# A graph network in two layers: maxima of gathered rows half a step later, the dense layer, projection and attention a whole step later

## Chip, cores and metric

One Trainium2 chip, one of its cores. The metric is the device time of one execution, in microseconds (us).

## What is computed

The inputs are node features x (8 graphs, 2048 nodes, 256 features) and an adjacency matrix adj of zeros and ones (8 x 2048 x 2048, about 16 ones in a row). Cut to what matters:

```python
# layer 0
h = maximum(layernorm(x), 0)
vals, idx = top_k(where(adj != 0, -arange(N), -inf), 25)    # the first 25 neighbours of each node
feats = where(valid, h[idx], -inf)                          # gathered rows, 25 per node
agg = feats.max(axis=2)                                     # with 0 too, for nodes of at most 25 neighbours
x = x + relu(concat([h, agg]) @ W0 + b0)                    # the dense layer
# layer 1: attention over the same adjacency, 4 heads of 64
h = maximum(layernorm(x), 0)
hp = einsum('bnd,hde->bhne', h, W1)                         # the projection
w = leaky_relu(e_src[i] + e_dst[j]) where adj is 1, else -1e9
out = relu(softmax(w) @ hp + bias) + hp                     # then a layer norm per head, gamma, beta
x = x + out
```

## The kernel before

The nodes are cut into 128 tiles of 128 rows (16 tiles in a graph), and the attention into 128 units: a unit is one head for four tiles of a graph. One loop over steps (`for j in STEPS`, with i = j + 1) runs on every engine, each step divided into 16 slots (`for s in range(NT)`). The order of the work is written out by hand: each engine's loop says for every slot which stage of which tile or unit it does there. The engines meet only through semaphores, and every engine's and queue's instructions run in the order in which they were written.

What happens to tile k, by the step j in which it is done:

- Step k - 1 (tile i): the mask. SyncE (SP) has loaded the adjacency (load_adj, line 371, slots 4 and 8 of the step before), ScalarE makes a bf16 mask (line 1021), TensorE turns it (line 887), ScalarE copies it out (line 1031), and TensorE packs it into keys (group_bytes, line 900).
- Step k (tile i - 1): first_neighbours (line 536), in 21 pieces over slots 0 to 10. The last piece (line 577) writes the 25 row numbers of each node into idx. GpSimd (line 512) then issues 25 indirect DMAs, one row number of all 128 nodes each (line 524), into two tiles: gath[0] for the first 12, gath[1] for the other 13. Before each group it waits until VectorE has taken the maxima of that group of the tile before (`red_ok`, line 522). There is one buffer per group.
- Step k + 1 (tile i - 2): take_max (line 585) reduces each group in two halves of 128 features: group 0 in slots 5 and 6, group 1 in slots 13 and 14 (MAXES, line 786). At slot 15 whole_max (line 594) joins the two into agg.
- Step k + 2 (tile i - 3): the dense layer. TensorE turns hx and agg at slot 1 (line 870), ScalarE copies them at slot 3, TensorE multiplies at slot 5 (dense0, line 890), VectorE adds and normalises in slots 7 to 12 (residual_norm, line 598), TensorE turns and projects at slots 13 and 15 (project1, line 920). ScalarE copies the projection out at slot 0 of the next step (line 1047), and SP stores it (line 395).
- After the 16 tiles of a graph: factors (step 16b + FACTORS) and values (VALUES), which prepare the attention of graph b, and then its 16 units, one a step from EDGES on. In each slot of a unit ScalarE makes rb (line 1100), VectorE makes gt from it (line 709), and TensorE multiplies (line 953); unit_rows (line 719) finishes the unit over the next two steps.

So in most steps a unit of graph b - 1 runs beside a tile of a later graph; in the first 20 steps there are tiles alone, in the last 20 units alone. During the first 14 steps VectorE also normalises the features of the other graphs (norm_quarter, line 620), whose loads and stores SP issues (lines 457 and 462).

TensorE, ScalarE and SP have the same loop with the same offsets: `tile_at(i - 3)` for the dense layer and projection, `tile_at(i - 4)` for what follows them. SP loads hx (line 378) at slot 12, two steps before it is used; one of four buffers is free for it once x1 of the tile four earlier has been stored (store_x1, line 391, slot 7) and normalised.

The few lines that set the order of the gathers and their maxima:

```python
FACTORS, VALUES, EDGES = NT + 2, NT + 3, NT + 4
MAXES = {5: (0, 0), 6: (0, 1), 13: (1, 0), 14: (1, 1)}
if tile_at(i - 2) is not None and s in MAXES:
    take_max(i - 2, *MAXES[s])
if tile_at(i - 2) is not None and s == 15:
    whole_max(i - 2)
# GpSimd, tile k, group g
free(pool, red_ok, 2 * ((k - 1) * NR + g + 1) if k else 0)
```

Of the kernel before, what the change touches and what calls it, by code (L numbers as in the profile page):

```python
# [32 lines left out]
NT = N // P  # L33
# [16 lines left out]
NB = B * NT  # L50
UNITS = B * NQ * H
D, DR = 7, 4
AHEAD, BEHIND = 3, 2
FACTORS, VALUES, EDGES = NT + 2, NT + 3, NT + 4
VOFF = 5
# [39 lines left out]
def graph_layers(nc, x, adj, w0, b0, w1, a_src, a_dst, bias1, gamma1, beta1, c_ident, c_bits, c_base, c_bit, c_ofs, out):  # L95
    with ExitStack() as ctx:
# [187 lines left out]
        def tile_at(k):  # L284

            return k if 0 <= k < NB else None
# [60 lines left out]
        def whole_run(block):  # L347

            @block.sync
            def _(sp):  # L350
# [115 lines left out]
                for j in STEPS:  # L466
                    i = j + 1
                    for s in range(NT):
# [10 lines left out]
                        if j == -1 and s == 5:  # L479
                            load_weights()  # L480
                            sp.wait_ge(const_ok, 2)
                            sp.dma_start(table_g[:, N, :], zero_b).then_inc(zero_out, 16)
                        if s == 0 and tile_at(i - 4) is not None:
                            store_projected(i - 4)
                        if value_at(j, s, -3) is not None:
# [12 lines left out]
                        if s == 6 and v is not None and v % H == H - 1:  # L498
                            store_out(v // H)
                        if s == 7 and tile_at(i - 3) is not None:  # L500
                            store_x1(i - 3)
                        if s == 9 and u is not None and u % H == 0:
# [27 lines left out]
            def _(dve):  # L530
# [254 lines left out]
                NORM = {7: (0,), 8: (1,), 9: (2,), 11: (3,), 12: (4,)}  # L785
                MAXES = {5: (0, 0), 6: (0, 1), 13: (1, 0), 14: (1, 1)}
                def preamble():
# [38 lines left out]
                for j in STEPS:  # L826
                    i = j + 1
                    for s in range(NT):
# [17 lines left out]
                        for piece in NORM.get(s, ()):  # L846
                            if tile_at(i - 3) is not None:
                                residual_norm(i - 3, piece)
                        if tile_at(i - 1) is not None and tb is not None:
                            first_neighbours(i - 1, tb)  # L850
                        if u1 is not None and rb_ is not None:
                            unit_rows(u1, rb_)
                        if tile_at(i - 2) is not None and s in MAXES:
                            take_max(i - 2, *MAXES[s])
                        if tile_at(i - 2) is not None and s == 15:
                            whole_max(i - 2)
                        b = batch_at(j, FACTORS)
# [9 lines left out]
            def _(pe):  # L867
# [22 lines left out]
                def dense0(k):  # L890
                    pe.wait_ge(hT_ok, k + 1)

                    free(pe, x1_ok, k)
                    free(pe, bytes_ok, min(k + 3, NB))
                    o = kps[:, NG:2 * NG]
                    for i in range(4):
                        mm(o, hT[:, i, :], w0_sb[:, i, :], start=(i == 0), stop=False)  # L897
                    mm(o, ones[0:1, :], b0_sb[:], start=False, stop=True).then_inc(lin_ok, 1)

                def group_bytes(k):  # L900


                    pe.wait_ge(mT_ok, 2 * k + 2)
                    free(pe, x1_ok, k - 2)
                    free(pe, bytes_ok, k)
# [4 lines left out]
                def turn_h1(k):  # L910
                    pe.wait_ge(h1_ok, k + 1)
                    b = batch_at(k + 2, FACTORS)
                    if b is not None:
# [63 lines left out]
                for j in STEPS:  # L977
                    i = j + 1
                    for s in range(NT):
                        if s == 1 and tile_at(i - 3) is not None:  # L980
                            turn_activations(i - 3)
                        if s == 5 and tile_at(i) is not None:
                            turn_mask(i, 0)
                        if s == 5 and tile_at(i - 3) is not None:
                            if i == 3:
                                pe.wait_ge(weight_in, 16 * 9)
                            dense0(i - 3)
                        b = batch_at(j, FACTORS)
# [4 lines left out]
                        if s == 13 and tile_at(i) is not None:  # L993
                            group_bytes(i)
                        if s == 13 and tile_at(i - 3) is not None:
                            turn_h1(i - 3)
                        if s == 15 and tile_at(i - 3) is not None:
                            project1(i - 3)
                        u, t = masked_at(j, s)
# [7 lines left out]
            def _(act):  # L1007
# [114 lines left out]
                for j in STEPS:  # L1122
                    i = j + 1
                    for s in range(NT):
# [10 lines left out]
                        u0, u1, u2 = (unit_at(j - EDGES - d) for d in range(3))  # L1135
                        if s == 0 and tile_at(i - 4) is not None:
                            projected_out(i - 4)
                        if s in (3, 7) and tile_at(i) is not None:
                            make_mask(i, s // 7)
                        if s == 3 and tile_at(i - 3) is not None:  # L1140
                            activations_out(i - 3)
                        if s in (6, 10) and tile_at(i) is not None:
                            mask_out(i, s // 8)
                        b = batch_at(j, FACTORS)
                        if b is not None and s in (9, 10):
                            factors(b, s - 9)
                        if s == 10 and tile_at(i - 3) is not None:
                            root1(i - 3)
                        if s == 10 and u1 is not None and u1 < UNITS - NQ * H:
                            row_sums(u1)  # L1150
                        if s == 13 and u1 is not None:
                            row_squares(u1)
                        if s == 12 and tile_at(i - 3) is not None:
                            normalise(i - 3)
                        if s == 14 and tile_at(i - 3) is not None:
                            h1_out(i - 3)
                        u = masked_out_at(j, s)
# [222 lines left out]
```

## Time and profile before

| | |
|---|---|
| median of 3 runs | 5020.77 us (5017.56 to 5023.78) |
| the profiled execution | 5026.68 us, of which the span from its first to its last instruction is 5022.5 us |
| mean granted TensorE clock in it | 0.851 of full speed |
| busy: VectorE, TensorE, GpSimd, ScalarE | 82%, 69%, 62%, 58% of the span |
| DMA traffic | 901 MB, mean 179 GB/s |

How to read it: DVE is VectorE, PE is TensorE (PEld its weight loads), ACT is ScalarE, POOL is GpSimd, SP is SyncE. An engine's idle time is put down to what ended it. In a view of waits a row says: engine, line and tile that waited, `<-` what it waited for, then us in total, times, and the longest. For GpSimd "issue" is the time between two gathers in which it waited for nothing that the profile shows. A DMA that GpSimd issues lands later than its row ends; when VectorE waited for it, the start of VectorE's row tells when.

### The profile page before, as it was taken

To read this page: it belongs to the slowest core of one execution; us is meant where nothing else is said; L and a number is where in the kernel's file an instruction comes from. 1 tells how busy PE (TensorE), PEld (TensorE's weight loads), DVE (VectorE), ACT (ScalarE), POOL (GpSimd) and SP (SyncE) were. 2 spreads that over 40 slices of the span, in tenths; PEclk is the share of its full clock that TensorE was granted. 3 is DMA by queue.
4 is the path that set the end of the run, shared out by engine and by line. 5 is a ranking of instruction groups with operands and counts; after the bars stand their busy time and mean duration, and the time that the engine had idled before them with its cause. 6 is when DMAs were issued, how large, how long until landed. Compare 5 with 4: busy or idle time off the path is not lost. (4 is left out here: it accounts for less than half of the span.)

```text
span 5022.5 us, 142022 instructions
## 1 busy us (share of the span) xinstructions
PE 3457.1 (69%) x56348; PEld 3093.5 (62%) x56348; DVE 4116.7 (82%) x9952; ACT 2925.7 (58%) x7058; POOL 3131.2 (62%) x3204
## 2 busy tenths in 40 slices
PE   1223336777687777778587776777577776887898
PEld 0112126766576766677477766677577765776798
DVE  4666678888988889888988889888988888888666
ACT  3323225666666666666666666666666666665776
POOL 3556676776577766777677766767667766776000
PEclk9555558999799988999799987999799987988899
DMA  6677667777677776787677776777667776776221
GB/s 186 191 195 197 188 194 183 192 205 194 162 187 194 198 194 176 202 201 192 159 198 196 202 194 176 198 189 197 171 183 195 201 195 181 190 200 148 69 74 32
DMA packets 427900, 901.29 MB, mean 179 GB/s; under 512 B 77401, under 2 KB 242914, under 8 KB 427234
## 3 DMA queue, kind: packets, MB, share of 16 engines
q0 software_dynamic: 153600, 419.64, 39.3%
q1 hardware_dynamic: 273634, 472.57, 28.6%
q8 instruction: 444, 7.27, 0.6%
q14 instruction: 222, 1.82, 0.1%
HBM read 757.15 MB, written 134.75 MB: 178 GB/s over the span
## 5 line engine op out<-in xcount | busy, mean ns | idle before, releaser
L524 POOL DMA_INDIRECT gath<-table,idx x3200 | 3131.0, 978 | 1492.9 <-issue 944.4
L1100 ACT ACTIVATE rb<-srcb,kd 128x512 bf16<-128x512 f32 x2048 | 1430.5, 717 | 1237.5 <-DVE gt L709 1213.8
L953 PE MATMUL acc<-val,gt 128*128 128x130 bf16 x24576 | 1784.0, 234 | 143.7 <-DVE gt L709 128.9
L591 DVE TENSOR_REDUCE part<-gath 128x128 f32<-128x1536 f32 (+1 forms) x512 | 1478.3, 2888 | 386.1 <-DMA gath<-table,idx 371.1
L953 PEld LDWEIGHTS acc<-val,gt 128*128 128x128 bf16 x24576 | 1629.0, 105 | 243.0 <-DVE gt L709 160.4
L709 DVE TENSOR_TENSOR gt<-rb,maskq 128x512 bf16<-128x512 bf16 x2048 | 850.4, 418 | 101.8 <-ACT rb L1100 51.4
L969 PE MATMUL macc<-val,maskq 128*128 128x65 bf16 x24576 | 863.2, 196 | 35.6 <-issue 32.3
L969 PEld LDWEIGHTS macc<-val,maskq 128*128 128x128 bf16 x24576 | 827.1, 99 | 39.3 <-issue 39.1
L887 PE MATMUL tps<-identb,mask_h 128*128 128x128 bf16 x2048 | 181.5, 240 | 419.0 <-ACT mask_h L1021 418.6
L887 PEld LDWEIGHTS tps<-identb,mask_h 128*128 128x128 bf16 x2048 | 140.1, 108 | 449.0 <-ACT mask_h L1021 435.4
L876 PE MATMUL cps<-ident,hx 128*128 128x128 f32 x256 | 68.8, 361 | 338.2 <-ACT eT L1054 221.0
L1031 ACT ACTIVATE mT<-tps,minus 128x1024 bf16<-128x1024 bf16 x256 | 281.3, 1099 | 31.0 <-PE tps L887 30.9
L925 PE MATMUL cps<-r,h1T 128*128 128x264 f32 x512 | 187.4, 498 | 161.0 <-ACT h1T L1045 160.1
L917 PE MATMUL cps<-ident,h 128*128 128x128 f32 x256 | 64.7, 339 | 328.1 <-ACT h L1041 327.1
L1021 ACT ACTIVATE mask_h<-adj_h,minus 128x1024 bf16<-128x1024 int32 x256 | 290.4, 1135 | 0.0
L897 PE MATMUL kps<-w_sb,hT 128*128 128x256 f32 x1024 | 286.4, 428 | 0.8 <-ACT hT L1013 0.7
L1086 ACT CAST val<-flat 128x520 bf16<-128x520 f32 x256 | 157.3, 619 | 206.4 <-DVE flat L695 162.9
L876 PEld LDWEIGHTS cps<-ident,hx 128*128 128x128 f32 x256 | 31.6, 173 | 361.8 <-DVE agg L596 342.1
L917 PEld LDWEIGHTS cps<-ident,h 128*128 128x128 f32 x256 | 28.7, 157 | 338.1 <-ACT h L1041 337.8
L925 PEld LDWEIGHTS cps<-r,h1T 128*128 128x128 f32 x512 | 107.9, 234 | 203.1 <-ACT h1T L1045 189.0
L897 PEld LDWEIGHTS kps<-w_sb,hT 128*128 128x128 f32 x1024 | 207.5, 213 | 31.9 <-ACT hT L1013 1.6
L553 DVE MAX8 k<-key 128x8 f32<-128x256 f32 x512 | 214.9, 420 | 1.2
(134 smaller groups left out, 3911.1 us busy)
## 6 DMA issues: line engine op xcount, KB each, us to landing
adj_h<-adj SPq DMA_DIRECT2D x256, 512.0 KB
maskT_d<-mT SPq DMA_DIRECT2D x128, 512.0 KB
maskq<-maskT_d SPq DMA_DIRECT2D x128, 512.0 KB
gath<-table,idx POOLq DMA_INDIRECT x3200
srcb<-src_d SPq DMA_DIRECT2D x128, 256.0 KB
hp_d<-hps SPq DMA_DIRECT2D x128, 130.0 KB
hpl<-hp_d SPq DMA_DIRECT2D x128, 130.0 KB, 4.5
hq<-hp_d SPq DMA_DIRECT2D x32, 520.0 KB
```

The costliest lines, as they stand in the source:

```text
L524: pool.indirect_dma_start(out=gath[g][:, i, :], out_offset=None, in_=table[0:(b + 1) * ROWS], in_offset=bass.IndirectOffsetOnAxis(ap=idx[k ...
L553: top.done(v.max(eight, key[:]))
L591: v.tensor_reduce(part[:, g, c], gath[g][:, :, c].rearrange("p s c -> p c s"), AX_X, ALU.max)\
L709: v.tensor_tensor(gt[n % D][:].rearrange("p (t r) -> p t r", t=Q), rb[n % DR][:].rearrange("p (t r) -> p t r", t=Q), maskq[q % 2][:, :, jt ...
L887: ins = turn(tps[:, i * P:(i + 1) * P], mask_h[hf][:, i * P:(i + 1) * P], identb[:])
L897: mm(o, hT[:, i, :], w0_sb[:, i, :], start=(i == 0), stop=False)
L925: mm(cps[:, 0:W1N], h1T[:, i, :], r1[:, i, :], start=(i == 0), stop=(i == 1))
L953: ins = mm(o, gt[n % D][:, t * P:(t + 1) * P], val[:, jt * H + h, part, :], start=(jt == 0 and part == 0 and t % 2 == 0), stop=(jt == NT - ...
L969: ins = mm(macc[:, t * w:(t + 1) * w], maskq[q % 2][:, t, jt, :], val[:, jt * H + h, part, E + 1:V], start=(t == 0 and jt == 0 and part == ...
L1021: a.activation(mask_h[hf][:], adj_h[hf][:], ACT.Square, bias=minus1[:, 0:1], scale=4.0, accum_out=chk[k // NT % 2][:, 0, m % (2 * NT):m % ...
L1031: a.activation(mT[k % 2][:, hf * (NT // 2):(hf + 1) * (NT // 2), :].rearrange("p t r -> p (t r)"), tps[:], ACT.Sign, bias=minus1[:, 0:1], ...
L1100: a.activation(rb[n % DR][:], srcb[h % 2][:], ACT.Relu, bias=kd[b % 2][:, jt, h:h + 1], scale=BIG).then_inc(relu_ok, 1)
```

## The change

The maxima of group 0 move to slots 13 and 14 of the same step, those of group 1 to slots 5 and 6 of the next step, and whole_max to slot 7 there. A constant DENSE = 4 takes the place of the 3 in the offsets of the dense layer, the projection and what follows, on all engines, and FACTORS, VALUES and EDGES grow by one. The waits that name a tile are shifted with it. There is one step more in STEPS.

```diff
-FACTORS, VALUES, EDGES = NT + 2, NT + 3, NT + 4
+DENSE = 4
+FACTORS, VALUES, EDGES = NT + DENSE - 1, NT + DENSE, NT + DENSE + 1
...
# SP
-                        if s == 0 and tile_at(i - 4) is not None:
-                            store_projected(i - 4)
+                        if s == 0 and tile_at(i - DENSE - 1) is not None:
+                            store_projected(i - DENSE - 1)
...
-                        if s == 7 and tile_at(i - 3) is not None:
-                            store_x1(i - 3)
+                        if s == 7 and tile_at(i - DENSE) is not None:
+                            store_x1(i - DENSE)
...
# VectorE
-                MAXES = {5: (0, 0), 6: (0, 1), 13: (1, 0), 14: (1, 1)}
+                MAXES = {13: (0, 0, 0), 14: (0, 0, 1), 5: (1, 1, 0), 6: (1, 1, 1)}
...
                         for piece in NORM.get(s, ()):
-                            if tile_at(i - 3) is not None:
-                                residual_norm(i - 3, piece)
+                            if tile_at(i - DENSE) is not None:
+                                residual_norm(i - DENSE, piece)
...
-                        if tile_at(i - 2) is not None and s in MAXES:
-                            take_max(i - 2, *MAXES[s])
-                        if tile_at(i - 2) is not None and s == 15:
-                            whole_max(i - 2)
+                        late, g, half = MAXES.get(s, (None, None, None))
+                        if late is not None and tile_at(i - 2 - late) is not None:
+                            take_max(i - 2 - late, g, half)
+                        if s == 7 and tile_at(i - 3) is not None:
+                            whole_max(i - 3)
...
# TensorE
-                    free(pe, bytes_ok, min(k + 3, NB))
+                    free(pe, bytes_ok, min(k + DENSE, NB))
...
-                    free(pe, x1_ok, k - 2)
+                    free(pe, x1_ok, k - DENSE + 1)
...
-                    b = batch_at(k + 2, FACTORS)
+                    b = batch_at(k + DENSE - 1, FACTORS)
...
-                        if s == 1 and tile_at(i - 3) is not None:
-                            turn_activations(i - 3)
+                        if s == 1 and tile_at(i - DENSE) is not None:
+                            turn_activations(i - DENSE)
...
```

The remaining lines of the diff replace `i - 3` by `i - DENSE` (and `i - 4` by `i - DENSE - 1`) in the same way: dense0, turn_h1 and project1 on TensorE, and projected_out, activations_out, root1, normalise and h1_out on ScalarE.

## Rows read from the trace of the kernel before

**Rows 1.** The page: busy time of the engines, and three of the costliest groups.

```profile
PE 3457.1 (69%) x56348; PEld 3093.5 (62%) x56348; DVE 4116.7 (82%) x9952; ACT 2925.7 (58%) x7058; POOL 3131.2 (62%) x3204
...
L524 POOL DMA_INDIRECT gath<-table,idx x3200 | 3131.0, 978 | 1492.9 <-issue 944.4
...
L591 DVE TENSOR_REDUCE part<-gath 128x128 f32<-128x1536 f32 (+1 forms) x512 | 1478.3, 2888 | 386.1 <-DMA gath<-table,idx 371.1
...
L876 PEld LDWEIGHTS cps<-ident,hx 128*128 128x128 f32 x256 | 31.6, 173 | 361.8 <-DVE agg L596 342.1
```

**Rows 2.** Windows: the plain stretches; stretch, us, then busy (instructions) per engine.

```profile
848.10:1255.30 407.20, 311.76 (x5280) 281.67 (x5280) 350.66 (x846) 254.05 (x637) 290.48 (x300) 0.93 0.77 195
...
4270.30:4605.80 335.50, 264.41 (x4369) 238.29 (x4370) 291.87 (x707) 208.25 (x526) 240.29 (x250) 0.90 0.73 184
sum 2773.20, PE 2153.53 PEld 1939.64 DVE 2393.91 ACT 1732.55 POOL 1989.51; mean PE 307.65 PEld 277.09 DVE 341.99 ACT 247.51 POOL 284.22
```

**Rows 3.** Waits of VectorE and GpSimd in one plain stretch, 1420.7 to 1827.9.

```profile
DVE part L591 <- DMA gath<-table,idx: 41.4, 14, 6.6
DVE negm L758 <- ACT f L1105: 6.2, 12, 0.5
DVE rs L614 <- ACT rs L1037: 6.2, 12, 0.5
...
POOL gath L524 <- issue: 88.7, 291, 0.3
```

**Rows 4.** Windows: one plain step without a wait for gathers; the end.

```profile
4539.40:4570.00 30.60, 26.05 (x415) 23.36 (x416) 29.17 (x72) 21.11 (x54) 20.57 (x22) 0.83 0.58 136
4605.80:4637.50 31.70, 24.55 (x408) 22.03 (x408) 22.41 (x42) 15.62 (x42) 14.37 (x15) 0.93 0.58 149
4637.50:4657.90 20.40, 19.25 (x348) 18.40 (x349) 11.23 (x37) 13.27 (x34) 0.00 (x0) 0.86 0.37 106
4765.10:4986.20 221.10, 221.10 (x4995) 220.79 (x4993) 150.19 (x443) 159.96 (x339) 0.00 (x0) 1.00 0.19 58
```

**Rows 5.** Timeline of VectorE, tiles 124 to 127: start, us, instruction, idle before.

```profile
4532.58 2.99 DVE L591 TENSOR_REDUCE part<-gath 128x128 f32<-128x1664 f32 x1 [4.63 <-DMA gath<-table,idx]
...
4548.29 2.82 DVE L591 TENSOR_REDUCE part<-gath 128x128 f32<-128x1536 f32 x1
...
4552.59 2.79 DVE L591 TENSOR_REDUCE part<-gath 128x128 f32<-128x1536 f32 x1
...
4560.26 0.17 DVE L577 TENSOR_SCALAR idx<-c 128x25 uint32<-128x25 f32 x1
...
4597.87 2.97 DVE L591 TENSOR_REDUCE part<-gath 128x128 f32<-128x1664 f32 x1 [5.46 <-DMA gath<-table,idx]
...
4630.74 2.98 DVE L591 TENSOR_REDUCE part<-gath 128x128 f32<-128x1664 f32 x1 [5.29 <-DMA gath<-table,idx]
```

**Rows 6.** Groups of GpSimd: a plain stretch (1420.7 to 1827.9), a heavy one (1827.9 to 1955.3).

```profile
L524 POOL DMA_INDIRECT gath<-table,idx x303 | 293.3, 968 | 115.0 <-issue 88.7 <-DVE idx L577 25.4 <-DVE part L591 0.9
...
L524 POOL DMA_INDIRECT gath<-table,idx x73 | 77.9, 1067 | 50.3 <-DVE idx L577 29.0 <-issue 21.3
```

**Rows 7.** Timeline of GpSimd: last gather of tile 124, first and last of 126, last of 127.

```profile
4523.12 1.06 POOL L524 DMA_INDIRECT gath<-table,idx  x1 [0.30 <-issue]
...
4560.70 0.94 POOL L524 DMA_INDIRECT gath<-table,idx  x1 [3.81 <-DVE idx L577]
...
4591.29 0.95 POOL L524 DMA_INDIRECT gath<-table,idx  x1 [0.30 <-issue]
...
4623.35 1.09 POOL L524 DMA_INDIRECT gath<-table,idx  x1 [0.30 <-issue]
```

**Rows 8.** Waits of VectorE in the first 590 us.

```profile
DVE part L591 <- DMA gath<-table,idx: 30.5, 8, 9.1
```

**Rows 9.** Waits of VectorE in one first light step after values, 2524.0 to 2560.2.

```profile
DVE gt L709 <- PE acc L953: 2.7, 2, 2.5
DVE part L591 <- DMA gath<-table,idx: 1.8, 1, 1.8
```

More of the change, by code:

```diff
@@ L979, in _ @@
                     for s in range(NT):
-                        if s == 1 and tile_at(i - 3) is not None:
-                            turn_activations(i - 3)
+                        if s == 1 and tile_at(i - DENSE) is not None:
+                            turn_activations(i - DENSE)
                         if s == 5 and tile_at(i) is not None:
                             turn_mask(i, 0)
-                        if s == 5 and tile_at(i - 3) is not None:
-                            if i == 3:
+                        if s == 5 and tile_at(i - DENSE) is not None:
+                            if i == DENSE:
                                 pe.wait_ge(weight_in, 16 * 9)
-                            dense0(i - 3)
+                            dense0(i - DENSE)
                         b = batch_at(j, FACTORS)
@@ L994, in _ @@
                             group_bytes(i)
[L995 to L998, printed above, removed]
+                        if s == 13 and tile_at(i - DENSE) is not None:
+                            turn_h1(i - DENSE)
+                        if s == 15 and tile_at(i - DENSE) is not None:
+                            project1(i - DENSE)
                         u, t = masked_at(j, s)
@@ L1135, in _ @@
                         u0, u1, u2 = (unit_at(j - EDGES - d) for d in range(3))
-                        if s == 0 and tile_at(i - 4) is not None:
-                            projected_out(i - 4)
+                        if s == 0 and tile_at(i - DENSE - 1) is not None:
+                            projected_out(i - DENSE - 1)
                         if s in (3, 7) and tile_at(i) is not None:
                             make_mask(i, s // 7)
-                        if s == 3 and tile_at(i - 3) is not None:
-                            activations_out(i - 3)
+                        if s == 3 and tile_at(i - DENSE) is not None:
+                            activations_out(i - DENSE)
                         if s in (6, 10) and tile_at(i) is not None:
@@ L1146, in _ @@
                             factors(b, s - 9)
-                        if s == 10 and tile_at(i - 3) is not None:
-                            root1(i - 3)
+                        if s == 10 and tile_at(i - DENSE) is not None:
+                            root1(i - DENSE)
                         if s == 10 and u1 is not None and u1 < UNITS - NQ * H:
@@ L1152, in _ @@
                             row_squares(u1)
[L1153 to L1156, printed above, removed]
+                        if s == 12 and tile_at(i - DENSE) is not None:
+                            normalise(i - DENSE)
+                        if s == 14 and tile_at(i - DENSE) is not None:
+                            h1_out(i - DENSE)
                         u = masked_out_at(j, s)
```

## Prediction

> **What bounds the kernel now.** I read the page first. VectorE is busy 4116.7 of 5022.5 us, more than any other engine, and it waits for gathered rows for 371.1 us; TensorE works 69% of the span, and its weight loads wait 342.1 us for the maxima [rows 1]. That makes VectorE the engine to follow, and its wait for gathers the largest single loss. The second reading is where that wait sits. Between the start of the attention units and the last tile there are 82 "plain" steps, in which no batch's factors or values are made: seven stretches, 2773.2 us together, so 33.8 us a step [rows 2]. In one such stretch of 12 steps VectorE waits 41.4 us for gathers, 3.4 us a step, and 0.5 us each for two ScalarE results [rows 3]. A plain step in which no gather was waited for took 30.6 us, of which VectorE worked 29.17 [rows 4]; 30.6 is its floor, and 30.6 + 3.4 gives the 33.8 within 0.2.
>
> The third reading is the timeline of VectorE and of GpSimd, to see what makes the rows late. In tiles 124 to 127 the waits of over 4 us stand before the maximum of the second group (13 rows, 1664 elements) [rows 5]. GpSimd issues a gather every 0.968 + 88.7/291 = 1.273 us [rows 3, 6], so 25 gathers take it 31.8 us. That is more than VectorE's 30.6: **once VectorE stops waiting, GpSimd is the next bound**. The present loop spans two tiles: from the second maximum of tile 124 (4532.58) to the indices of tile 126 (4560.26) 27.7 us; gathers from 4560.70 to the end of the last at 4592.24, 31.5 us; landing until the maximum starts at 4597.87, 5.6 us: 65.3 us for two steps, 32.6 each [rows 5, 7]. With the longer landings seen for other tiles (8.4 us for 124, 6.3 us for 127 [rows 5, 7]) this reaches the measured 33.8.
>
> **The change, part by part.**
>
> The maxima of the first group go from slots 5 and 6 to 13 and 14, those of the second from 13 and 14 to 5 and 6 of the next step. No instruction is added: both groups still have two reduces, 2.8 and 3.0 us. What is bought is eight slots between gather and use. The price is that a gather buffer is freed eight slots later, and each group has one buffer, so GpSimd now waits for the maxima where it waited for the indices. Behind that wait stand only gathers, and VectorE waits for them half a step later or more. Three loops are left, and the longest sets a plain step.
> - GpSimd's own: 25 x 1.273 = 31.8 us.
> - VectorE's: 30.6 us, unchanged, since it has the same work.
> - The buffer of the second group: its two reduces must end before GpSimd may refill it. In slots 5 and 6 a pair takes from 4548.29 to 4552.59 + 2.79, 7.1 us, plus twice 0.2 for the longer form, 7.5; restart 0.3; 13 gathers 16.2; landing 5.6 to 8.4, I take 7.0, nearest the mean of the three [rows 5 to 7]. Sum 31.0, between 29.6 and 32.4. The first group's loop is shorter: 12 gathers and shorter reduces.
>
> GpSimd's 31.8 is the longest, and where a landing is over 7.8 us the second buffer exceeds it; for that I add 0.3 and take **32.1 us**, bounds 31.8 and 33.0. 81 plain steps (one fewer, below) x 32.1 = 2600 against 2773: **-173 us**.
>
> The Trainium skill, "DMA: Bandwidth & Descriptors", section "Anatomy of one DMA", gives a fixed cost of about 2 us for a gather of this kind. This trace does not agree: behind a streak of 25 the last rows take 5.6 to 8.4 us. By the page's figure the second buffer's loop would be an estimated 26 us, the step GpSimd's bare 31.8, and the sum 24 us lower.
>
> Dense layer, projection, factors, values and attention one step later. Every offset moves by one, on VectorE, TensorE, ScalarE and SP alike, so the order between them within a step stays; SP's stores and loads move with their producers, and only the load into hx, which did not move, now stands one step rather than two behind the store that frees its buffer. That store is issued at slot 7 of the step before and the load at 12, over a step later: nothing. whole_max goes from slot 15 to 7, the turn of the activations stays at slot 1, so TensorE's 342.1 us of waiting for agg goes; I cost it at nothing, because TensorE is not among the waits of VectorE in the plain stretch [rows 3]. The next late thing there is the turn's other wait, for the projection's copy out of the shared PSUM tile, as now.
>
> One step longer. The pipeline gets one step with tile work and no units, one attention-only step at the end, and one joint step fewer (the 81). The step in front has little for VectorE; GpSimd sets it: **+31.8 us**. At the end, now: 31.7 us for the step in which the last maxima are taken, then 20.4, and later 221.1/13 = 17.0 a step [rows 4]. After, the last second maximum is one step later, still behind 25 gathers and a landing. I take **+20 us** (bounds 17, a pure attention step, and 32, another step like the first).
>
> Head. In the first 590 us VectorE waits 30.5 us for gathers [rows 8], among longer waits for the layer-norm loads of other batches. The gather waits go, but the loads' chain keeps part: half, **-15 us** (0 to -30).
>
> First light step after a batch's values. There are seven of them; one shows 1.8 us of gather wait and 2.7 for TensorE [rows 9]; 14 us over the seven. TensorE's backlog takes half: **-7 us** (0 to -14).
>
> Sum: -173 + 32 + 20 - 15 - 7 = -143. The profiled execution took 5026.7 us, 5.9 above the median of 5020.8; I take the difference from the median: **4877 us**. All good ends (31.8; -30, -14, +17) give -192, so 4829; all bad ends (33.0; 0, 0, +32) give -36, so 4985.
>
> **The rivals.**
>
> *The gather buffers bind (slower).* VectorE could end its maxima on time and still find the refill late, because GpSimd may start it only then. Place: the second group, between slot 6 and slot 5 of the next step. Price: 24.0 us plus the landing. The sum is zero where a step costs 33.9 us, a landing of 9.9; at 11 us the step is 35.0, 81 of them 2835, and the total 5020.8 + 62 + 32 + 20 - 22 = 5113. For it: landings already reach 8.4, and GpSimd would no longer pause before a tile (3.8 us before tile 126), so a backlog in the queues need not drain. Against: none of the three is near 9.9, and tile 127, issued straight behind 126, landed in 6.3 [rows 5, 7]. Chance 0.08. "Double-buffer for performance" is a best practice of the Trainium skill's page "Trainium Kernel Development and Optimization"; a longer hold on single buffers goes against it, and no run here shows a second buffer.
>
> *Issuing slows as VectorE fills up.* In the heavy stretch, where values are made, a gather takes 1.067 us rather than 0.968 [rows 6]. At that rate 25 cost 34.3 us, the gain is gone and the new step is left: 81 x 34.3 = 2778, total 5020.8 + 5 + 32 + 20 - 22 = 5056. Against: the gathers of tile 126 began inside a step with VectorE at 95% and still took 31.5 us [rows 4, 7], so it seems to be the heavy steps' own instructions. Half of that slowing (33.0 a step) gives 4950, inside my range; over 33.9 I give 0.04. "GPSIMD Engine Reference", section "Key points", of the Trainium skill says that GpSimd shares its SBUF interfaces with VectorE; the heavy stretch agrees, the dense plain step does not.
>
> *The wait only moves.* If landings stretch along with the time they are given, a step falls to 33 to 33.7 and the total lies between 4950 and 5008. Chance 0.18, 0.15 of it faster by more than a measurement can tell.
>
> *More than I count.* Without its stall TensorE could run closer behind VectorE in the heavy steps and after them, and the head could give all it has: 4740 to 4820. GpSimd's rate speaks against more in the plain steps. Chance 0.06.
>
> **How the numbers follow.** Forecast case 0.64 (4829 to 4960); rivals 0.08, 0.04, 0.18, 0.06. The range 4820 to 4985 holds the first and most of "only moves"; the slower rivals, the largest gains and some of the middle stay out, about 0.2. About 0.2% is what a measurement of this kernel can tell from no change. Faster: 0.64 + 0.06 + 0.15 = 0.85; within 0.2%: the other 0.03 of "only moves" and 0.01 of the slower rivals, 0.04; slower: the rest of those two, 0.11.
>
> **What would show it.** Right: VectorE's wait for gathers falls from 371 to under 150 us, GpSimd waits less for indices and more for VectorE's maxima, and plain steps even out near 32 us instead of swinging between 30.6 and 36; the wait for agg is gone, and one more 17 to 20 us step stands at the end. Wrong: plain steps at 33.8 or more with GpSimd waiting long for the second maxima (first rival), or gathers that average over 1.05 us there (second), or VectorE waiting at new lines for ScalarE or TensorE, which would mean that its floor of 30.6 us needed the old slack.

## The result, and the profile after

The changed kernel takes 5170.1 us (median of four runs, 5168.5 to 5172.7) against 5022.3 us for the kernel before on the same chip: a ratio of 1.029, 95% interval 1.0275 to 1.0308. It is slower by 2.9%, where 4877 us, a gain, was forecast. The profiled execution has a span of 5170.9 us. The page of the changed kernel, in the parts that answer to [rows 1] (lines of VectorE and GpSimd have moved by one, those of TensorE and ScalarE by two):

```profile
PE 3478.2 (67%) x56348; PEld 3108.1 (60%) x56348; DVE 4118.8 (80%) x9952; ACT 2904.4 (56%) x7058; POOL 3247.8 (63%) x3204
...
L525 POOL DMA_INDIRECT gath<-table,idx x3200 | 3247.6, 1015 | 1510.9 <-issue 914.7
...
L592 DVE TENSOR_REDUCE part<-gath 128x128 f32<-128x1536 f32 (+1 forms) x512 | 1472.3, 2877 | 409.2 <-DMA gath<-table,idx 379.7
L971 PE MATMUL macc<-val,maskq 128*128 128x65 bf16 x24576 | 940.4, 202 | 74.8 <-issue 73.2
```

The work is the same: VectorE is busy for as long as before. Its wait for gathers, which was to fall under 150 us, is 379.7 where it was 371.1. Only the wait of TensorE for agg has gone from the page. A gather's issue has become longer, 1015 ns for 978. In the last row, TensorE's masked sums, a wait has grown that comes back below: 73.2 us in which TensorE waits for nothing that the profile shows. Before, it was 32.3:

```profile
L969 PE MATMUL macc<-val,maskq 128*128 128x65 bf16 x24576 | 863.2, 196 | 35.6 <-issue 32.3
```

The plain stretches of the changed kernel, first and last of seven and their sum (columns as in [rows 2]):

```profile
910.10:1322.20 412.10, 316.85 (x5283) 285.33 (x5282) 350.15 (x846) 251.28 (x636) 302.36 (x301) 0.90 0.80 193
...
4417.90:4720.40 302.50, 239.90 (x3952) 215.65 (x3950) 263.57 (x638) 185.03 (x473) 225.24 (x225) 0.90 0.77 186
sum 2769.70, PE 2149.60 PEld 1937.47 DVE 2365.03 ACT 1692.98 POOL 2046.52; mean PE 307.09 PEld 276.78 DVE 337.86 ACT 241.85 POOL 292.36
```

There are 81 steps in 2769.7 us, 34.2 each, against 33.8 before. The forecast had 32.1. The waits of VectorE and then of GpSimd in the third of these stretches, twelve steps:

```profile
DVE part L592 <- DMA gath<-table,idx: 46.7, 11, 5.9
DVE rs L615 <- ACT rs L1039: 6.2, 12, 0.5
```
```profile
POOL gath L525 <- issue: 88.5, 281, 3.2
POOL gath L525 <- DVE part L592: 21.5, 20, 3.5
```

VectorE waits 3.9 us a step for gathers, where it waited 3.4 in the stretch shown of the kernel before, and the gathers wait for VectorE's maxima (part): each of the two holds the other up. One turn of that loop, first on VectorE (the maxima of a second group, then those of the next):

```profile
2301.62 2.94 DVE L592 TENSOR_REDUCE part<-gath 128x128 f32<-128x1664 f32 x1 [4.10 <-DMA gath<-table,idx]
2305.99 2.96 DVE L592 TENSOR_REDUCE part<-gath 128x128 f32<-128x1664 f32 x1
...
2336.67 2.94 DVE L592 TENSOR_REDUCE part<-gath 128x128 f32<-128x1664 f32 x1 [4.20 <-DMA gath<-table,idx]
```

and on GpSimd the first, second and last gather of the 13 that fill the buffer between them:

```profile
2309.21 0.94 POOL L525 DMA_INDIRECT gath<-table,idx  x1 [1.89 <-DVE part L592]
2310.46 1.91 POOL L525 DMA_INDIRECT gath<-table,idx  x1 [0.30 <-issue]
...
2325.89 0.94 POOL L525 DMA_INDIRECT gath<-table,idx  x1 [0.30 <-issue]
```

The pair of maxima takes from 2301.62 to 2308.95, 7.3 us; 0.3 later the refill starts; its 13 issues end at 2326.83, 17.6 later; the rows are there, and the next maximum starts, at 2336.67, 9.8 us after that. Sum 35.1: the loop, with no slack in it, is the step. The same four terms as means over 60 tiles of plain steps (the ends of instructions in the two timelines), for this kernel, the one before, and runs that follow:

| kernel | pair | until refill | issue of second group | landing | sum |
|---|---|---|---|---|---|
| before | 6.2 | 4.1 | 16.2 | 7.2 | 33.7 |
| changed | 7.4 | 0.5 | 17.3 | 8.9 | 34.1 |
| 13 and 12 rows | 7.0 | 1.5 | 15.4 | 8.5 | 32.4 |
| 14 and 11 rows | 6.6 | 3.3 | 13.8 | 8.4 | 32.2 |
| transfers moved | 7.4 | 1.2 | 17.0 | 7.2 | 32.9 |

"Until refill" is the slack of the buffer. Before, it was 4.1 us; after, 0.5, little more than the restart. "Landing" ends when VectorE starts the maximum. Where VectorE comes later than the rows, it also holds time in which they already lie there: VectorE waited over 0.5 us in 57 of 60 tiles of the changed kernel and 53 with the transfers moved, but only in about 40 and 35 of the two kernels with other row counts, whose landings are therefore upper bounds.

Where the 148 us between the two profiled spans lie, cut at the starts of the units, beside the forecast's terms (heavy steps are those in which a graph's factors and values are made; a first light step is the one after them):

| stretch | before | changed | difference | forecast |
|---|---|---|---|---|
| head, until the first unit | 770.3 | 828.9 | +59 | +32 - 15 |
| first light steps after values (7) | 255.1 | 295.5 | +40 | -7 |
| heavy steps and the first unit's | 807.2 | 826.4 | +19 | 0 |
| plain steps (82, then 81) | 2773.2 | 2769.7 | -4 | -173 |
| from the step that takes the last maxima on | 416.6 | 450.6 | +34 | +20 |

### The profile page after: what moved, and what is told of

It is laid out like the page before. It is cut to its first block and busy times, and to the rows that moved or that the text cites. A ratio compares the mean times of both kernels' runs of the same rounds, so it can differ in the third digit from the quotient of the medians.

```text
span 5170.9 us, 142023 instructions
## 1 busy us (share of the span) xinstructions
PE 3478.2 (67%) x56348; PEld 3108.1 (60%) x56348; DVE 4118.8 (80%) x9952; ACT 2904.4 (56%) x7058; POOL 3247.8 (63%) x3204
## 5 line engine op out<-in xcount | busy, mean ns | idle before, releaser
L525 POOL DMA_INDIRECT gath<-table,idx x3200 | 3247.6, 1015 | 1510.9 <-issue 914.7
L1102 ACT ACTIVATE rb<-srcb,kd 128x512 bf16<-128x512 f32 x2048 | 1415.0, 715 | 1289.5 <-DVE gt L710 1277.8
L955 PE MATMUL acc<-val,gt 128*128 128x130 bf16 x24576 | 1712.3, 229 | 351.9 <-DVE gt L710 348.3
L955 PEld LDWEIGHTS acc<-val,gt 128*128 128x128 bf16 x24576 | 1557.6, 102 | 439.7 <-DVE gt L710 371.2
L592 DVE TENSOR_REDUCE part<-gath 128x128 f32<-128x1536 f32 (+1 forms) x512 | 1472.3, 2877 | 409.2 <-DMA gath<-table,idx 379.7
L971 PE MATMUL macc<-val,maskq 128*128 128x65 bf16 x24576 | 940.4, 202 | 74.8 <-issue 73.2
L971 PEld LDWEIGHTS macc<-val,maskq 128*128 128x128 bf16 x24576 | 906.2, 104 | 79.5 <-issue 79.3
L889 PE MATMUL tps<-identb,mask_h 128*128 128x128 bf16 x2048 | 210.5, 265 | 560.1 <-ACT mask_h L1023 560.1
L889 PEld LDWEIGHTS tps<-identb,mask_h 128*128 128x128 bf16 x2048 | 157.4, 119 | 609.4 <-ACT mask_h L1023 596.1
L628 DVE BATCH_NORM_STATS2 st<-x 128x6 f32<-128x256 f32 x128 | 45.0, 414 | 229.1 <-DMA x<-x 229.0
L575 DVE MAX8 c<-cand 128x8 f32<-128x200 f32 x512 | 184.9, 361 | 1.1
```

Of the source, the lines that this page charges most:

```text
L525: pool.indirect_dma_start(out=gath[g][:, i, :], out_offset=None, in_=table[0:(b + 1) * ROWS], in_offset=bass.IndirectOffsetOnAxis(ap=idx[k ...
L592: v.tensor_reduce(part[:, g, c], gath[g][:, :, c].rearrange("p s c -> p c s"), AX_X, ALU.max)\
L889: ins = turn(tps[:, i * P:(i + 1) * P], mask_h[hf][:, i * P:(i + 1) * P], identb[:])
L955: ins = mm(o, gt[n % D][:, t * P:(t + 1) * P], val[:, jt * H + h, part, :], start=(jt == 0 and part == 0 and t % 2 == 0), stop=(jt == NT - ...
L971: ins = mm(macc[:, t * w:(t + 1) * w], maskq[q % 2][:, t, jt, :], val[:, jt * H + h, part, E + 1:V], start=(t == 0 and jt == 0 and part == ...
L1102: a.activation(rb[n % DR][:], srcb[h % 2][:], ACT.Relu, bias=kd[b % 2][:, jt, h:h + 1], scale=BIG).then_inc(relu_ok, 1)
```

## The experiments

**The split of a tile's rows.** The first question was whether the second group's buffer sets the step. Two kernels give the groups other sizes, one line each.

```diff
-GROUPS = (range(0, 12), range(12, S))
+GROUPS = (range(0, 14), range(14, S))
```

> The changed kernel with 14 rows in the first group of gathers and 11 in the second, instead of 12 and 13. Theory A (a plain step is the loop of the second group's one buffer: maxima 7.5, restart 0.3, issue 17.4, landing 9.2, together the measured 34.3 us): the loop loses two gathers of 1.33 and 0.8 of maxima and falls to 30.9, GpSimd's own 25 gathers at 1.015 + 0.30 become the bound, 32.9; 81 plain steps x -1.3 and some 10 us in the heavy steps: about 5055 us. Theory B (the rows of a tile are late because 25 gathers as a whole take so long to be served, however they are grouped): the last row lands when it did, 5160 to 5175 us.

Measured: 4939.7 us, 0.982 of the kernel before (0.980 to 0.985), 230 us under the changed kernel. Theory A holds, B falls. The gain is twice what A was given: the plain steps went to 32.2, not 32.9, 161 us; the head gave 36 and the heavy steps 21. The sum of the plain stretches, and GpSimd's waits in the third of them:

```profile
sum 2608.40, PE 2089.05 PEld 1867.72 DVE 2364.93 ACT 1692.12 POOL 1984.67; mean PE 298.44 PEld 266.82 DVE 337.85 ACT 241.73 POOL 283.52
```
```profile
POOL gath L525 <- issue: 91.3, 297, 0.7
POOL gath L525 <- DVE part L592: 0.6, 2, 0.3
```

GpSimd hardly waits for maxima any more: its own 25 issues are the step (in this stretch 25 x (0.98 + 0.31) = 32.2 us), the bound that the forecast had named.

The same by one row:

```diff
-GROUPS = (range(0, 12), range(12, S))
+GROUPS = (range(0, 13), range(13, S))
```

> The changed kernel with 13 rows in the first group and 12 in the second. By the loop of the second buffer one gather of 1.33 us and 0.4 of maxima go: 34.2 to 32.5, hardly over GpSimd's 32.2 (the measured step of the 14 and 11 split): 4950 to 4990 us. If the split matters in another way (say by where the last rows land), the gain is half of that of two rows: 5055 us.

Measured: 4988.5 us (0.9935; 0.992 to 0.995), plain steps 32.4. The loop's arithmetic gave 32.5. One gather fewer in the late group takes away 1.8 of the 2.0 us by which the changed kernel's plain step lies over GpSimd's 32.2.

**The added step alone.**

```diff
-                MAXES = {13: (0, 0, 0), 14: (0, 0, 1), 5: (1, 1, 0), 6: (1, 1, 1)}
+                MAXES = {5: (0, 0, 0), 6: (0, 0, 1), 13: (0, 1, 0), 14: (0, 1, 1)}
...
-                        if s == 7 and tile_at(i - 3) is not None:
+                        if s == 3 and tile_at(i - 3) is not None:
                             whole_max(i - 3)
```

(whole_max also waits for TensorE's turn of the tile before.)

> The changed kernel with the maxima back in slots 5, 6, 13 and 14 of their old step (the whole maximum at slot 3 of the next), so that only the dense layer, projection and attention are one step later. Plain steps should be those of the kernel before, 33.8 us, one fewer. Theory C (what the head, the first light steps after values and the tail lost, 59 + 40 + 34 us, comes from the added step): 5022 - 34 + 133, about 5120 us. Theory D (it comes from where the maxima and so the gathers now lie; the added step costs only its length at both ends): 5022 - 34 + 32 + 20, about 5040 us.

Measured: 5035.9 us, 1.0021 (1.0008 to 1.0034). Theory D: the dense layer, projection and attention cost 14 us by standing one step later; in the profiled execution the head is 27 us longer and the end 25, for one plain step fewer. The other 134 us of the changed kernel belong to where the maxima lie: a first light step, say, takes 37.3 us here and 42.2 there.

**A smaller shift of the maxima, without the added step.** In the kernel before, the second group alone moves, first by two slots.

```diff
-                MAXES = {5: (0, 0), 6: (0, 1), 13: (1, 0), 14: (1, 1)}
+                MAXES = {5: (0, 0, 0), 6: (0, 0, 1), 15: (0, 1, 0), 0: (1, 1, 1)}
...
-                        if tile_at(i - 2) is not None and s == 15:
-                            whole_max(i - 2)
+                        if s == 0 and tile_at(i - 3) is not None:
+                            whole_max(i - 3)
```

One slot, and four (with four, whole_max stands at slot 2, TensorE's turn at 3 and ScalarE's copy at 4):

```diff
-                MAXES = {5: (0, 0), 6: (0, 1), 13: (1, 0), 14: (1, 1)}
+                MAXES = {5: (0, 0), 6: (0, 1), 14: (1, 0), 15: (1, 1)}
```
```diff
-                MAXES = {5: (0, 0), 6: (0, 1), 13: (1, 0), 14: (1, 1)}
+                MAXES = {5: (0, 0, 0), 6: (0, 0, 1), 1: (1, 1, 0), 2: (1, 1, 1)}
...
```

> The kernel before with the second group's maxima one slot later, in 14 and 15, nothing else moved. Same loop: it loses the work of one slot, 2 to 3 us over two steps, so 82 x -1.0 to -1.5: 4900 to 4940 us. If the landings stretch with the time they get: 5020 us.

> The kernel before with the second group's maxima two slots later, in 15 and in 0 of the next step, the whole maximum at 0 and nothing else moved. If the loop of the kernel before (65.3 us over two tiles) is what sets its plain step, it loses the 3 to 6 us of VectorE's work in two slots, 1.5 to 3 a step, down to GpSimd's 31.8 to 32.9: 82 x -0.9 to -2.0, so 4860 to 4950 us. If the landings stretch with the time they get: 5020 us.

> The kernel before with the second group's maxima four slots later, in 1 and 2 of the next step, the whole maximum at 2, the turn of the activations at slot 3 of TensorE and their copy at 4 of ScalarE; no step is added. If the wait for gathers is all that falls, plain steps go from the 33.2 us of the two slots to GpSimd's 32.2 to 32.6: 4870 to 4910 us. If the later turn makes the projection's chain late (VectorE waiting for ScalarE's root or for TensorE): 4950 us or more.

Measured: 4977.0 us for one slot (0.991; 0.989 to 0.992), 4948.4 for two (0.985; 0.983 to 0.987), 4989.5 for four (0.994; 0.992 to 0.995). One slot gave 45 us, where 82 to 122 had been expected: plain steps fell by 0.3 us to 33.5, not by 1.0 to 1.5. Two slots reach the edge of their range: plain steps 33.2 us. So the prediction's loop over two tiles, 65.3 us, is borne out only in part as what sets the step of the kernel before. With four, plain steps stay at 33.2, but for another reason. VectorE's waits over the whole span, first with two slots, then with four:

```profile
DVE part L591 <- DMA gath<-table,idx: 298.1, 107, 11.0
...
DVE gt L709 <- ACT rb L1101: 65.7, 159, 2.1
...
DVE var L762 <- ACT var L1114: 25.4, 19, 2.5
```
```profile
DVE gt L709 <- ACT rb L1101: 167.5, 263, 2.1
DVE var L762 <- ACT var L1114: 110.3, 114, 2.5
...
DVE part L591 <- DMA gath<-table,idx: 87.4, 26, 12.2
```

The wait for gathers goes from 298 to 87 us and ScalarE's two results take its place (102 and 85 us more); the heavy steps cost 30 us more besides. Slack for the gathers alone was to be had without another step, for two slots at least (three were not tried).

**What stalls TensorE in the first light steps.** The changed kernel, its first light step from 1456.0 on, TensorE's timeline (start, us, instruction, idle before):

```profile
1460.76 0.86 PE L955 MATMUL acc<-val,gt 128*128 128x130 bf16 x12
1461.46 0.93 PE L971 MATMUL macc<-val,maskq 128*128 128x65 bf16 x25
1468.34 1.43 PE L971 MATMUL macc<-val,maskq 128*128 128x65 bf16 x23 [5.95 <-issue]
1469.58 1.49 PE L955 MATMUL acc<-val,gt 128*128 128x130 bf16 x12
```

In the middle of 48 equal products it stops for 5.95 us, and the profile names nothing that it waits for. In the trace's packets, a fetch of 16 KB on the queue that carries instructions begins at 1464.6 us, 10.7 after the one before it, and TensorE goes on 1.4 us after its end. The same holds for all ten stops of over 1 us that the masked sums show in or just before the seven first light steps, 32 us together: each ends 1.3 to 1.5 us after a fetch has ended. The kernel before has no such stop there. From 1456 to 1468 the 16 DMA engines are busy with gathers for 0.85 of their time. Two theories: the fetch stands behind the gathers (F), or the dense run of products outruns it anyway (G). A thinned gather fetches 64 bytes a row instead of 1024, and the rest of each row is left out. The first attempt thinned the gathers of the tile before by mistake:

```diff
+                thin = table.rearrange("r (a c) -> (r a) c", c=16)
...
+                            w = 16 if k > NT and k % NT == 4 - g else C
                             pool.indirect_dma_start(
-                                out=gath[g][:, i, :], out_offset=None, in_=table[0:(b + 1) * ROWS],
+                                out=gath[g][:, i, 0:w], out_offset=None, in_=(table if w == C else thin)[0:(b + 1) * ROWS],
```

> The changed kernel with the gathers that run in the seven first light steps after values (second group of tiles 19, 35, ... and first group of tiles 20, 36, ...) fetching 64 bytes a row instead of 1024: part of the rows is left out, the instructions are the same. Theory F (TensorE's instructions come late there because their fetch stands behind the gathered rows: stalls of 2 to 6 us without a releaser in the middle of the masked sums): the stalls shrink, a first light step falls from 42.2 to about 37 us, 7 x -5, some 5130 us. Theory G (these steps hold more work for TensorE than they have time for, whatever the gathers do): 42 us stay, 5165 us.

Measured: 5145.5 us (1.0253; 1.0235 to 1.0272), first light steps 42.1: as G has it, but gathers of full width were still running beside the stall, so it tells nothing about F. The next run thins the right ones:

```diff
-                            w = 16 if k > NT and k % NT == 4 - g else C
+                            w = 16 if k > NT and k % NT == 5 - g else C
```

> The changed kernel with 64 bytes a row instead of 1024 in the gathers that run while TensorE works through the first light step's masked sums: second group of tiles 20, 36, ... and first group of tiles 21, 37, ... (the first thin run had thinned those of one tile before, whose rows land in the step ahead; its DMA time beside the stall was still 0.93 gathers). Part of the rows is left out, the instructions are the same. Theory F (the fetch of TensorE's instructions stands behind the gathered rows): no stall without a releaser over 1 us in these steps, 42 us fall to 37 or less, about 5110 to 5135 us. Theory G (the dense run of products outruns the fetch by itself): stalls of 3 to 6 us stay, 5150 us.

Measured: 5110.5 us (1.0168; 1.0148 to 1.0188). First light steps fall from 42.2 to 35.5 us, 47 of the 60 us won. From 1456.0 to 1503.2 VectorE waits for no gather in the changed kernel, so it is not their landing that is saved. The sums over the seven steps, changed kernel and this run:

```profile
sum 295.30, PE 243.81 PEld 223.69 DVE 206.35 ACT 155.74 POOL 167.26; mean PE 34.83 PEld 31.96 DVE 29.48 ACT 22.25 POOL 23.89
```
```profile
sum 248.60, PE 221.19 PEld 202.86 DVE 205.54 ACT 154.58 POOL 167.84; mean PE 31.60 PEld 28.98 DVE 29.36 ACT 22.08 POOL 23.98
```

The same place in this run:

```profile
1450.41 0.93 PE L973 MATMUL macc<-val,maskq 128*128 128x65 bf16 x25
1451.55 0.87 PE L973 MATMUL macc<-val,maskq 128*128 128x65 bf16 x23 [0.21 <-issue]
1452.26 0.86 PE L957 MATMUL acc<-val,gt 128*128 128x130 bf16 x12
```

The stop of 5.95 us is one of 0.21, and of the ten stops one is left, of 1.4 us. Theory F: bytes of gathers make TensorE's instructions late. That it is the fetch is read from the packets' times; that it is the gathers is what the run shows. How they delay the fetch is not shown.

A part of the 47 us is TensorE's clock. Windows of the changed kernel just before the stop of 5.95 us and just after it (columns as in [rows 2]; the clock is third from the end):

```profile
1461.46:1462.40 0.94, 0.93 (x28) 0.84 (x26) 0.67 (x2) 0.00 (x0) 0.82 (x1) 1.00 0.87 83
1468.34:1472.00 3.66, 3.66 (x38) 3.45 (x38) 0.79 (x3) 0.00 (x0) 2.75 (x4) 0.50 0.43 128
```

The granted clock was full before the stop and half, the lower of its two levels, after it: 25 products before took 0.93 us, 23 after it 1.43. Over the seven first light steps it was 0.86 to 1.00, in the thinned run 0.94 to 1.00. What the stops and what the clock cost was not measured apart.

**Spreading the masked sums**, on the 14 and 11 split: the second unit's four parts go from slots 12 to 15 of the first unit's step to slots 4 to 7 of their own, the third's from 8 to 11 to 12 to 15, with their copies out of PSUM at slots 8 and 1.

```diff
...
+            if r == 1 and 4 <= s < 8:
+                return u, s - 4
+            if r == 1 and s >= 12:
+                return u + 1, s - 12
...
```

> The 14 and 11 split (4939.7 us) with TensorE's masked sums spread out after values: the second unit's in slots 4 to 7 of its own step instead of 12 to 15 of the step before, the third unit's in 12 to 15 instead of 8 to 11. If those steps stall because 576 products with their weight loads follow one another without a pause (fetch or work alike), first light steps fall from 42.6 to 34 to 37 us and half of that may come back in the next step: 4895 to 4920 us. If they are held up by something else: 4940 us.

Measured: 4886.6 us (0.974; 0.972 to 0.976), first light steps 32.5 us, and nothing comes back in the plain steps (32.2). The same edit in the kernel before:

> The kernel before with the masked sums spread out and nothing else. There the first light step takes 36.4 us and waits some 1.8 us for gathers; the spread one of the split kernel takes 32.5. If the spreading only mends what the moved maxima broke, 5010 to 5022 us; if it is worth its 10 us a step by itself, 4950; between them, 7 x 3 to 4, about 4995.

Measured: 5023.9 us (0.9995; 0.998 to 1.001): no change. There TensorE did not stop at this place, and the spreading only mends what the moved gathers broke.

**SP's transfers.** In the changed kernel the second group's gathers start in slot 7, where the buffer comes free, and SP's store of the mask and its loads into hx, slots 11 and 12, now run beside them. SP's queue in the loop shown above (L390 is the store, L385 and L386 the loads):

```profile
2315.03 0.33 SPq L390 DMA_DIRECT2D maskT_d<-mT  x1
2315.45 1.03 SPq L385 DMA_DIRECT2D hx<-table  x1
2316.52 0.94 SPq L386 DMA_DIRECT2D hx<-x  x1
```

```diff
-                        if s == 11 and tile_at(i) is not None:
-                            store_mask(i)
-                        if s == 12 and tile_at(i - 1) is not None:
-                            load_hx(i - 1)
+                        if s == 5 and tile_at(i - 1) is not None:
+                            store_mask(i - 1)
+                        if s == 5 and tile_at(i - 2) is not None:
+                            load_hx(i - 2)
```

> The changed kernel with the store of the mask and the loads into hx issued in slot 5 of the next step instead of slots 11 and 12, out of the stretch in which the second group's gathers are issued. Theory H (the loop's two mis-sized terms, issue 17.4 for 16.2 and landing 9.2 for 7.0, come from these transfers): the plain step falls from 34.2 to 32.5 to 33.2, with what goes in the head and the heavy steps 5050 to 5100 us. Theory I (landing and issue are the gathers' own): 34.2 stays, 5160 to 5175 us; where the transfers now meet the first group, its landings have 6 to 10 us to spare.

Measured: 4987.8 us (0.992; 0.990 to 0.994), 182 us under the changed kernel. Theory H, and more than it was given: the plain step falls to 33.0 (landing 8.9 to 7.2, issue only 17.3 to 17.0), 99 us; the head gives 37, first light steps 26, heavy steps 17. The sum of its plain stretches:

```profile
sum 2670.30, PE 2124.74 PEld 1908.64 DVE 2369.55 ACT 1694.61 POOL 2028.14; mean PE 303.53 PEld 272.66 DVE 338.51 ACT 242.09 POOL 289.73
```

Together with the split and the spread sums:

> The 14 and 11 split with the masked sums spread (4886.6 us) and the transfers of the run beside it in slot 5. GpSimd's 25 gathers bound its plain step (0.995 + 0.30 each, 32.2 to 32.4). Theory H: a gather falls towards 0.968 + 0.30, the step to 31.7, 4840 to 4870 us. Theory I: 4880 to 4895 us.

Measured: 4834.5 us, 0.962 (0.960 to 0.964), the fastest of all: 189 us under the kernel before. It is a little more than H was given, but not for H's reason: the plain steps stay at 32.2 and a gather at 995 ns. The gain is the head (31 us less than in the run with split and spread alone), the first light steps (30.8 us each, 12 us), and 4 to 6 us each in the plain steps, the heavy steps and the end. Its maxima, which wait 209 us for gathers where the changed kernel's wait 380, and the sum of its plain stretches:

```profile
L594 DVE TENSOR_REDUCE part<-gath 128x128 f32<-128x1792 f32 (+1 forms) x512 | 1479.9, 2892 | 230.6 <-DMA gath<-table,idx 209.0
```
```profile
sum 2605.50, PE 2112.21 PEld 1899.36 DVE 2363.85 ACT 1697.24 POOL 1988.07; mean PE 301.74 PEld 271.34 DVE 337.69 ACT 242.46 POOL 284.01
```

Is slot 5 a better place in any schedule? The kernel before with that edit alone, and the two-slot kernel with it:

> The kernel before with the store of the mask and the loads into hx in slot 5 of the next step and nothing else. Theory J (the transfers lengthen landings wherever the second group's gathers are the late ones, so also before): landings fall from 7.2 by about the 1.7 us of the changed kernel, half of that per step in a loop over two tiles, 82 x -0.8 and some of the head: 4930 to 4970 us. Theory K (they met only the changed kernel's second group, which its buffer held in slots 7 to 15): 5010 to 5025 us.

> The kernel before with the second group's maxima in slots 15 and 0 (4948.4 us) and those transfers in slot 5. Theory J: 4860 to 4900 us, and the plain step from 33.2 to 32.3 or less. Theory K: 4935 to 4950 us. Against the 4834.5 us of the changed kernel mended in three places it tells whether the added step and the half step of the maxima are worth having at all.

Measured: 5077.5 us (1.0101; 1.008 to 1.012) and 5016.5 us, 68 over the two-slot kernel's 4948.4. Both theories missed: here the edit costs. In those kernels the second group starts after the first, without a held buffer, and slot 5 lies within its stretch. The time that packets of SP's queue took on the 16 DMA engines while a second group was being issued (mean of the same 60 tiles), and its landing: before 4.2 and 7.2 us; the changed kernel 5.5 and 8.9; with the transfers moved 3.4 and 7.2; the kernel before with them moved 6.5 and 8.5. The transfers cost where they meet the gathers that are waited for next. Whether the half step of the maxima is worth having is not shown: 4834.5 us lies 114 under the two-slot kernel, but the 14 and 11 split was tried only on the changed kernel.

## Why the prediction was wrong

**What bounds the kernel** was read rightly: GpSimd's issuing is the floor once the rest is out of the way. The kernels with 14 and 11 rows stand on it, at 32.2 us. That this is within 0.1 of the 32.1 forecast is partly luck: the bound was put at 31.8, 0.3 was added for late landings, and it is the gathers that are slower there.

**The step that failed** is "the buffer of the second group ... 13 gathers 16.2; landing 5.6 to 8.4, I take 7.0 ... Sum 31.0, between 29.6 and 32.4". The loop was the right one and its sum was 34.1: issue 17.3, landing 8.9, restart 0.5, the pair 7.4. Of the missing 3.1 us, 1.9 are the landing and 1.1 the issue. So the plain steps gave 4 us instead of 173, which is 169 of the 291 us between forecast and result. Both terms were taken from the kernel before, where these gathers run in other slots. The change moved them to slots 7 to 15, under SP's store and loads, and the landing that was measured there was no longer theirs. Taking the loads out of that stretch brought the landing back to 7.2, near the 7.0. The sentence that costs SP's order at "nothing" is the same fault: it looked at one load and the store that frees its buffer, and not at which gathers the transfers now meet. The Trainium skill, "DMA: Bandwidth & Descriptors", section "Anatomy of one DMA", gives a fixed cost of about 2 us for one DMA of this kind. Behind the others of its group the last one took 7.2 us in the kernel before and 8.9 in this one, so the trace disagrees, and more in this kernel.

**The first rival**, to which 0.08 was given, is what happened, at its place and by its mechanism, the held buffer. Its break-even, a landing of 9.9 us, was not reached: its price, 24.0 us plus the landing, is 32.9 at 8.9, and the slower issue makes most of the rest. Its sum at the measured 34.2 us a step is 81 x 34.2 - 2773 = -3, and with its + 32 + 20 - 22 it comes to +27. The rest of the +148 lies in terms that it shared with the forecast.

**The other rivals.** Gathers do issue more slowly, 1015 ns for 978, but the 14 and 11 split runs at 996 and stands on the forecast's step. That the wait would only move was put at 4950 to 5008 us; it did move, and the step, 34.2 us, is longer than the 33.8 that it left. Nothing gave more than was counted.

**Head**, "+31.8" for the step in front and "half, -15" of the gather waits: +59. The step in front is borne out: with the added step alone the head is 27 us longer. In the first 590 us the gather waits, 30.5 us, did go; but VectorE's waits for the layer norm's rows, which were to keep a part of them, went from 170 to 229 us. The split makes the head 36 us shorter and these waits 194 us; in the last kernel they are 162. Which of its transfers stands behind which was not tried alone.

**First light step**, "TensorE's backlog takes half: -7": +40. That gathers moved in time could stop TensorE was no part of the forecast at all. **Heavy steps**, cost at nothing: +19, of which 14 are new waits for gathers, gone with the split. **End**, "+20, bounds 17 and 32": +34; the added step is 29.6 us long, 8.8 of it waiting for the last rows. **The added step** by itself was about right: + 32 + 20 less one plain step of 33.8 makes 18 us, and it cost 14.

What was said to show it wrong, "plain steps at 33.8 or more with GpSimd waiting long for the second maxima", is what the profile shows. Open are the slower issue of the second group, of which the moved transfers took back 0.3 of 1.1 us, and which transfers and rows meet in the head.

## What to carry to other kernels

A later consumer gives slack to the transfer and takes it from the buffer: write down the buffer's loop (use, restart, issue, landing) with terms for the slots in which the transfer will run, look up what else the queues carry there, and give the last group of rows less to fetch than the first. When a stream of gathers is moved in time, list what it now runs beside, bulk transfers and instruction-dense stretches of TensorE first. Here the same transfers, issued nine or ten slots later, were worth -182 us in one schedule and +53 in another.

## What the runs showed of the hardware that was not expected

TensorE stopped for 6 us in a run of equal products with no releaser in the profile, and went on 1.4 us after a late 16 KB fetch on an instruction queue; 64 bytes a row instead of 1024 in the gathers beside it made the stop 0.2. After the stop its granted clock was 0.50 until 1473.9, 5.6 us long. The last of 13 gathers was there for VectorE 7 to 9 us after its issue on average and after up to 13.3, depending on what else was in flight. Single issues of GpSimd took 1.1 to 1.9 us among others of 0.95, as in the rows of the loop.
